# A transformer layer on eight cores: first phase cut into steps of three products, SiLU by one ScalarE function, new orders of all engines

## The diff under test

The code of the first phase is moved into the order strings. Group 0's q and k (`first`) become 18 steps of three matmuls, in the same succession as before; the ten filler matmuls (`keep_busy(5)`; each call of it in float32 shows as two) between the two halves of the first weights are gone. Two of the six q and k blocks of group 1 (`second`, EARLY = 2) become nine steps of one product over two blocks, put between the first phase, v and the first scores; the x of group 1 is loaded in three pieces into the buffer of `x_gamma2`, with no wait. v of group 0, tile 0 multiplies all high parts first and waits for the low parts of its weights last. SiLU is one ScalarE activation with the bias b1; before it was Identity with scale 0.5 and Tanh on ScalarE, and (tanh + 1) times half_z on VectorE. The ring has 6 slots, not 3. The orders of all five engines are new, with other loads first: both halves of the first weights ahead of the first x.

```diff
 SYNC_ORDER = """
-    adj.0:0 wo.0:1 xT.1:0 wo.0:2 rows.0:0 heads.0:0-1 ident.0:0 xT.2:0 wo.0:0 w1.0:2 w2.0:1 w1.0:1 heads.1:0-1 w1.0:0
-    adj.1:0 x1.0:0 ctx.0:0-1 xT.3:0 w2.0:2 w2.0:0 rows.0:1 ctx.0:2-3 x_gamma2.0:0 adj.2:0 heads.2:0-1 ctx.1:0-1 x1.1:0
...
+    qk.0:0-1 x_first.0:0 cols.0:0 qk.0:2 x_first.0:1-2 qk.0:3 v.0:0-1 x_second.1:0 v.0:2 wo.0:1 x_second.1:1-2 rows.0:0
+    wo.0:2 heads.0:0-1 adj.0:0 xT.2:0 ident.0:0 x1.0:0 w1.0:1 xT.3:0 wo.0:0 heads.1:0-1 adj.1:0 w1.0:2 ctx.0:0-1 w2.0:1
...
 TENSOR_ORDER = """
-    v.0:0-1@0,1 qk.1:0@2 scores.0:0-1@3,4,5,6 qk.1:1-5@7,0,2,3,4 probsT.0:0@7,0 qk.2:0-3@2,3,1,5 context.0:0@4
-    scores.1:0@7,6 qk.2:4@0 probsT.0:1@4,2 v.1:0-1@3,1 qk.2:5@5 v.2:0-1@7,6 context.0:1@0 probsT.1:0@2,5
-    attention_out.0:0@4 scores.1:1@3,1 context.1:0@2 qk.3:0-2@5,0,3 attention_out.0:1@1 qk.3:3-5@5,0,3 probsT.1:1@4,1
...
+    first.0:0-17 second.1:0-2 v.0:0-1@0,1 second.1:3-7 scores.0:0-1@2,3,4,5 second.1:8 qk.1:2-5@0,1,2,6 probsT.0:0@3,7
+    v.1:0@0 qk.2:0-2@1,2,6 context.0:0@4 probsT.0:1@3,5 scores.1:0-1@7,1,2,6 context.0:1@4 v.1:1@5 attention_out.0:0@3
+    qk.2:3-4@7,1 probsT.1:0@0,5 qk.2:5@4 v.2:0-1@0,2 context.1:0@6 attention_out.0:1@5 qk.3:0-5@3,7,1,4,3,5 x1T.0:0@7
+    probsT.1:1@6,1 scores.2:0-1@4,3,5,6 x1T.0:1@1 context.1:1@7 v.3:0@4 attention_out.1:0@3
+    up.0:0-11@1,0,2,7,1,0,2,7,1,0,2,7 attention_out.1:1@1 down.0:0@5 down.0:1-5 down.0:6@0 down.0:7-9 x1T.1:0-1@2,7
...
 SCALAR_ORDER = """
-    qk.0:0-5 qk.1:0 w_hi.0:1-2 exp.0:0-3 qk.1:1-4 w_hi.0:5 qk.1:5 probsT.0:0 exp.0:4-7 ctxT_hi.0:0 w_hi.0:4 qk.2:0-3
-    w_hi.0:3 qk.2:4 exp.1:0-2 qk.2:5 exp.1:3 probsT.0:1 probsT.1:0 ctxT_hi.0:1 w_hi.0:6 w_hi.0:8 exp.1:4-6 qk.3:0-2
-    ctxT_hi.1:0 exp.1:7 squares1.0:0-1 qk.3:3-5 probsT.1:1 x1T_hi.0:0-1 exp.2:0-3 ctxT_hi.1:1 silu.0:0-6 exp.2:4-5
...
+    qk_hi.0:0-3 w_hi.0:0-2 qk.0:0-5 qk.1:0 exp.0:0-3 qk.1:1-5 w_hi.0:5 probsT.0:0 exp.0:4-7 qk.2:0 ctxT_hi.0:0 qk.2:1-2
+    w_hi.0:4 probsT.0:1 w_hi.0:7 exp.1:0-3 ctxT_hi.0:1 w_hi.0:8 probsT.1:0 exp.1:4-6 squares1.0:0 qk.2:3-5 exp.1:7
+    ctxT_hi.1:0 w_hi.0:9 qk.3:0 squares1.0:1 w_hi.0:6 qk.3:1-5 probsT.1:1 x1T_hi.0:0-1 w_hi.0:11 exp.2:0-1 ctxT_hi.1:1
+    exp.2:2-3 silu.0:0-11 exp.2:4-6 squares1.1:0-1 exp.2:7 x1T_hi.1:0-1 squares2.0:0-1 ctxT_hi.2:0 silu.1:0-4 exp.3:0
+    ctxT_hi.2:1 exp.3:1-3 silu.1:5-8 squares1.2:0 silu.1:9-10 squares1.2:1 silu.1:11 x1T_hi.2:0-1 exp.3:4-7 ctxT_hi.3:0
+    silu.2:0-2 squares2.1:0-1 silu.2:3-11 ctxT_hi.3:1 squares1.3:0-1 x1T_hi.3:0-1 silu.3:0 squares2.2:0-1 silu.3:1-4
...
 VECTOR_ORDER = """
-    xT_split.1:0 v.0:0 add_adj.0:0 max.0:0 add_adj.0:1 max.0:1 xT_split.2:0 norm.0:0-1 v.0:1 w_lo.0:2 add_adj.0:2
...
+    x_first.0:0 qk_lo.0:0 consts.0:0 x_first.0:1-2 qk_lo.0:1-2 w_lo.0:0-1 x_second.1:0-1 w_lo.0:2 x_second.1:2 v.0:0-1
+    add_adj.0:0 max.0:0 add_adj.0:1 max.0:1 xT_split.2:0 norm.0:0-1 add_adj.0:2 max.0:2 add_adj.0:3 probsT.0:0 max.0:3
+    norm.0:2-3 w_lo.0:5 ctxT_lo.0:0 probsT.0:1 add_adj.1:0 max.1:0 w_hi.0:3 add_adj.1:1 max.1:1 norm.1:0 v.1:0-1
+    norm.1:1 ctxT_lo.0:1 w_hi.0:10 w_lo.0:8 add_adj.1:2-3 max.1:2 probsT.1:0 max.1:3 residual1.0:0 xT_split.3:0
+    w_lo.0:7 residual1.0:1 norm.1:2-3 w_lo.0:9 x1_scaled.0:0 ctxT_lo.1:0 x1.0:0 x1_scaled.0:1 w_lo.0:6 x1.0:1
...
-    RING = 3
+    RING = 6
     PAIRS = KD
+    EARLY = 2
...
+        def xT_staged(g):
+
+            return second_xT if g == 1 else xT[:, :, :]
+
+        second_xT = x_gamma2[:, :, :].rearrange("p t n -> p (t n)").rearrange("p (k n) -> p k n", k=KD)
...
             def load_xT(g, _):
 
-                if g == 1:
+                if g == 2:
                     sp.wait_ge(first_xT_split.sem, KD)
                 else:
-                    sp.wait_ge(xT_split.sem, xT_split.at(g - 2, 1))
+                    sp.wait_ge(xT_split.sem, xT_split.at(g - 3, 1))
                 sp.dma_start(xT[:, :, :], group(xT_d, g, k=KD)).then_inc(xT_in.sem, 16)
...
             def load_x_gamma2(g, _):
 
-                if g > 0:
+                if g == 0:
+                    sp.wait_ge(second_xT_split.sem, KD)
+                else:
                     sp.wait_ge(z_done.sem, z_done.at(g - 1, TILES))
                 sp.dma_start(x_gamma2[:, :, :], group(x_d, g, k=TILES)).then_inc(x_gamma2_in.sem, 16)
...
-            def load_first_xT(k):
-                sp.dma_start(xT[:, k, :], group(xT_d, 0, k=KD)[:, k, :]).then_inc(first_xT_in[k].sem, 16)
-
-            sp.dma_start(stage[:, 0, 0:D], watt_d[0:P, 0:D]).then_inc(first_qk_in[0].sem, 16)
-            load_first_xT(0)
-            sp.dma_start(stage[:, 0, D : 2 * D], watt_d[0:P, D : 2 * D]).then_inc(first_qk_in[1].sem, 16)
-            for k in range(1, KD):
-                sp.dma_start(stage[:, k, 0 : 2 * D], watt_d[k * P : (k + 1) * P, 0 : 2 * D]).then_inc(qk_in[k].sem, 16)
-                load_first_xT(k)
-            sp.dma_start(cols[:, :], cols_d).then_inc(cols_in.sem, 16)
-            for k in range(KD):
+            def load_qk(_, n):
+
+                if n < 2:
+                    at = slice(n * D, (n + 1) * D)
+                    sp.dma_start(stage[:, 0, at], watt_d[0:P, at]).then_inc(first_qk_in[n].sem, 16)
+                else:
+                    k = n - 1
+                    sp.dma_start(stage[:, k, 0 : 2 * D], watt_d[k * P : (k + 1) * P, 0 : 2 * D]).then_inc(qk_in[k].sem, 16)
+
+            def load_first_xT(g, k):
+                sp.dma_start(xT_staged(g)[:, k, :], group(xT_d, g, k=KD)[:, k, :]).then_inc((first_xT_in, second_xT_in)[g][k].sem, 16)
+
+            def load_cols(_, n):
+                sp.dma_start(cols[:, :], cols_d).then_inc(cols_in.sem, 16)
+
+            def load_v(_, k):
                 sp.dma_start(stage[:, k, 2 * D : 3 * D], watt_d[k * P : (k + 1) * P, 2 * D : 3 * D]).then_inc(v_in[k].sem, 16)
+
             steps = {
+                "qk": load_qk, "x_first": load_first_xT, "x_second": load_first_xT, "cols": load_cols, "v": load_v,
...
-            def first_qk():
-
-                for k in range(KD):
-                    for m, (a, b) in enumerate(HI_LO):
-                        if m == 0:
-                            pe.wait_ge(hi_done["qk", k].sem, 1)
-                            pe.wait_ge(first_xT_hi_done.sem, k + 1)
-                        if m == 1:
-                            pe.wait_ge(first_xT_split.sem, k + 1)
-                        if m == 2:
-                            pe.wait_ge(lo_done["qk", k].sem, 1)
-                        for n in range(QK):
-                            if k == 0 and m == 0 and n == QK // 2:
-                                keep_busy(5)
-                                pe.wait_ge(hi_done["qk", 0].sem, 2)
-                            done = nc.tensor.matmul(
-                                bank("qk", 0, n)[:, 0:NT], (w_hi, w_lo)[a][:, k, tokens(n)], (xT_hi, xT_lo)[b][:, k, :],
-                                start=k == 0 and m == 0, stop=k == KD - 1 and m == 2,
-                            )
-                            if k == KD - 1 and m == 2:
-                                done.then_inc(qk_done.sem, 1)
+            def first_product(g, k, m, blocks):
+
+                hi_ready, split = (first_xT_hi_done, first_xT_split) if g == 0 else (second_xT_hi_done, second_xT_split)
+                if m == 0:
+                    pe.wait_ge(hi_ready.sem, k + 1)
+                if m == 1:
+                    pe.wait_ge(split.sem, k + 1)
+                if m == 2:
+                    pe.wait_ge(lo_done["qk", k].sem, 1)
+                a, b = HI_LO[m]
+                last = k == KD - 1 and m == 2
+                for n in blocks:
+                    done = nc.tensor.matmul(
+                        bank("qk", g, n)[:, 0:NT], (w_hi, w_lo)[a][:, k, tokens(n)], xT_parts(g)[b][:, k, :],
+                        start=k == 0 and m == 0, stop=last,
+                    )
+                    if last:
+                        done.then_inc(qk_done.sem, 1)
+
+            def first_qk(g, part):
+
+                k, m, half = part // 6, part // 2 % 3, part % 2
+                if m == 0:
+                    pe.wait_ge(hi_done["qk", k].sem, half + 1 if k == 0 else 1)
+                first_product(g, k, m, range(half * QK // 2, (half + 1) * QK // 2))
+
+            def second_qk(g, part):
+
+                k, m = divmod(part, 3)
+                if m == 0:
+                    pe.wait_ge(hi_done["qk", k].sem, 1)
+                first_product(g, k, m, range(EARLY))
 
             def project_qk(g, n):
 
-                if n == 0:
-                    pe.wait_ge(xT_split.sem, xT_split.at(g - 1, 1))
+                if g == 1 and n == EARLY:
+                    pe.wait_ge(second_xT_split.sem, KD)
+                if g > 1 and n == 0:
+                    pe.wait_ge(xT_split.sem, xT_split.at(g - 2, 1))
                 free_bank("qk", g, n)
                 product(
                     bank("qk", g, n)[:, 0:NT],
@@ -581,18 +605,31 @@
                 ).then_inc(qk_done.sem, 1)
 
             def project_v(g, t):
 ```

(85 more changed lines are left out.)

89 lines of the change are left out of this document (37 added, 52 removed).

## The program it belongs to

```python
def _L0_gnn_ref(x, attn_bias, wq, bq, ...):          # x (64, 128, 384), 8 heads of 48
    q, k, v = split_heads(x @ wq + bq), split_heads(x @ wk + bk), split_heads(x @ wv + bv)
    scores = jnp.einsum('bhqd,bhkd->bhqk', q, k) * 48 ** (-0.5) + attn_bias[:, None, :, :]
    attn = jax.nn.softmax(scores, axis=-1)
    ctx = jnp.einsum('bhij,bhjd->bhid', attn, v)
    attn_out = merge_heads(ctx) @ wo + bo
    x = _rmsnorm(x + attn_out, alpha1, gamma1)
    ff = jax.nn.silu(x @ w1 + b1) @ w2 + b2          # 384 -> 1536 -> 384
    return _rmsnorm(x + ff, alpha2, gamma2)

out = _layernorm(x + _L0_gnn_ref(x, adj, ...))
```

## Where the time went without the edit

| | before |
|---|---|
| time, median of 3 runs | 195.1 us (194.38 to 195.27) |
| profiled execution, span of the slowest core (core 7) | 193.0 us |
| spans of the eight cores in it | 190.6 to 193.0 us |
| granted TensorE clock, mean, all cores | 0.989 to 0.995 |
| TensorE (PE) busy | 182.6 us, 95% |
| VectorE (DVE) busy | 152.4 us, 79% |
| ScalarE (ACT) busy | 110.5 us, 57% |
| GpSimd (POOL) busy | 71.4 us, 37% |
| chain of waits | PE 81%, DMA 10%, SyncE's queue 3%, ACT 3%, DVE 2% |

### Its profile

The page is one execution under the profiler, slowest core; times in us unless marked ns, Lnnn a source line. Parts: engine busy times, 40 slices in busy tenths (PEclk is TensorE's granted clock), DMA queues, the critical chain, the costliest instruction groups (busy, mean ns, idle before and its releaser), DMA issues.

```text
span 193.0 us, 3909 instructions; the slowest of 8 cores (190.6 to 193.0 us)
## 1 busy us (share of the span) xinstructions
PE 182.6 (95%) x1418; PEld 176.8 (92%) x1418; DVE 152.4 (79%) x325; ACT 110.5 (57%) x323; POOL 71.4 (37%) x80
## 2 busy tenths in 40 slices
PE   7789899999999999999999999999999999999970
PEld 6688799899899999989999999999999999999960
DVE  1285589998999897996789999898577895688744
ACT  3254489982894867980576576436447325665520
POOL 2000202030705555513008962343874562574600
PEclk9999999999999999999999999999999999999996
DMA  5877699879350323006002320234203200200211
GB/s 92 225 212 218 124 279 312 264 184 320 138 149 23 111 54 90 2 15 145 0 2 56 82 80 0 59 128 109 84 3 102 82 5 0 82 3 0 82 41 41
DMA packets 12147, 19.27 MB, mean 100 GB/s; under 512 B 1504, under 2 KB 9952, under 8 KB 12128
## 3 DMA queue, kind: packets, MB, share of 16 engines
q1 hardware_dynamic: 12128, 19.02, 35.7%
HBM read 13.77 MB, written 1.57 MB: 80 GB/s over the span
## 4 chain that ended last, share of the span: by engine, by line
PE 81%; DMA 10%; SPq 3%; ACT 3%; DVE 2%; issue 1%
PE psum L515 69%; DMA stage<-w_in 4%; DMA xT<-xT_in 4%; PE psum L638 4%; PE psum L612 3%; DMA qkT_last<-qkT 2%; PE psum L564 2%; PE psum L661 1%; PE psum L622 1%; SPq L431 1%; ACT qkT L737 1%; ACT w_hi L719 1%; DVE y L1044 0%; ACT y L828 0%; DVE bn L1048 0%
## 5 line engine op out<-in xcount | busy, mean ns | idle before, releaser
L515 PE MATMUL psum<-x1T_hi,w_hi 128*128 128x256 f32 x162 | 45.5, 281 | 0.0
L515 PE MATMUL psum<-x1T_hi,w_lo 128*128 128x256 f32 x162 | 45.3, 280 | 0.0
L515 PE MATMUL psum<-x1T_lo,w_hi 128*128 128x256 f32 x162 | 45.2, 279 | 0.0
L1130 POOL TENSOR_TENSOR hT_lo<-hT,hT_hi 128x256 fp32r<-128x256 f32 x36 | 28.9, 815 | 41.4 <-DVE hT_hi L1003 41.3
L791 ACT ACTIVATE half_z<-psum,cols_scaled 128x256 f32<-128x256 f32 x48 | 22.5, 470 | 18.3 <-POOL hT_lo L1130 10.9
L515 PE MATMUL psum<-w_hi,hT_hi 128*128 128x384 f32 x96 | 32.9, 342 | 0.0
L515 PE MATMUL psum<-w_hi,hT_lo 128*128 128x384 f32 x96 | 32.3, 336 | 0.0
L515 PE MATMUL psum<-w_lo,hT_hi 128*128 128x384 f32 x96 | 32.2, 336 | 0.0
L995 DVE SCALAR_TENSOR_TENSOR hT<-hT,half_z 128x256 f32<-128x256 f32 x48 | 24.4, 525 | 9.9 <-ACT hT L795 9.7
L743 ACT ACTIVATE probs<-probs,neg_max 128x128 f32<-128x128 f32 x64 | 24.9, 392 | 11.5 <-DVE neg_max L933 11.5
L515 PEld LDWEIGHTS psum<-x1T_hi,w_hi 128*128 128x128 f32 x162 | 30.4, 187 | 0.4 <-issue 0.2
(11 more groups left out here) (113 smaller groups left out, 385.7 us busy)
## 6 DMA issues: line engine op xcount, KB each, us to landing
stage<-w_in SPq DMA_DIRECT2D x6, 768.0 KB, 9.2
probsT<-probs SPq DMA_DIRECT2D x16, 128.0 KB, 2.7
stage<-watt_in SPq DMA_DIRECT2D x8, 192.0 KB, 5.9
x<-x_in SPq DMA_DIRECT2D x4, 384.0 KB, 4.2
x_gamma<-x_in SPq DMA_DIRECT2D x4, 384.0 KB, 3.5
out<-y SPq DMA_DIRECT2D x8, 192.0 KB, 1.9
xT<-xT_in SPq DMA_DIRECT2D x3, 384.0 KB, 5.4
rows<-rows_in SPq DMA_DIRECT2D x1, 960.0 KB, 12.4
```

What stands on the lines that cost most here:

```text
L515: done = nc.tensor.matmul(out, left[a](step), right[b](step), start=first and n == 0 and m == 0, stop=last and n == len(steps) - 1 and m == 2,
L1130: nc.gpsimd.tensor_tensor(hT_lo[:, f, :], hT[:, f % RING, :], plain(hT_hi[:, f, :]), ALU.subtract).then_inc(hT_lo_by_pool.sem, 1)
```

## Measured

The edit cost 1.1% of the run time.

| | before | changed |
|---|---|---|
| time, median of 4 runs | 195.2 us | 197.3 us (197.02 to 197.49) |
| ratio | | 1.0111 (95% interval 1.0090 to 1.0132) |
| profiled execution, slowest core | 193.0 us (core 7) | 195.5 us (core 6) |
| spans of the eight cores | 190.6 to 193.0 us | 191.9 to 195.5 us |

What follows compares the result with a forecast made beforehand. The prediction took TensorE to bound the kernel, full from 40 us on. Only filled holes counted: 195.1 - 1.0 = 194.1 us, taken as 194.0, with a range of 192.3 to 196.2 us.

Steps and rivals of the forecast that it cites:

- the end of the first phase: First phase: the bytes ahead of its last piece stay the same, so it ends at about 15 us; no gain or loss counted.
- the strongest way to the other side: First phase: without 1.28 us of filler TensorE's clock halves, three or so six-matmul groups take twice as long; about 197 us.
- moved products fill holes: TensorE, 14 to 22 and 30 to 40 us: group 1 blocks and v's high parts fill most holes, 1.00 us at most.
- the forecast 1.0: TensorE's idle time to be filled: 8.00 - 7.24 us (14 to 22) plus 10.00 - 9.76 us (30 to 40).
- SiLU behind a full TensorE: ScalarE and VectorE: 20.1 us of second activation and VectorE's product go, 9 us of table loads return; no time change.
- the end: End of the kernel, from the last matmul to the store: unchanged.

## Looking back

### Why the prediction was wrong

The forecast was 194.0 us (192.3 to 196.2), a gain of 1.1; measured were 197.3, a loss of 2.1 (ratio 1.0111, 1.0090 to 1.0132).

**The main cause.** The slowdown has two main parts that experiments took up one by one, of about 1 us each in the mean over the cores; a third, of 0.6 to 1.0 us behind 45 us, was not examined, and 0.7 to 0.9 us were gained between them. (Of such a pair the first number adds up how late each matmul starts after the one before it, the second sets the work started by a given moment against that moment.) In the first phase TensorE has no work from the end of its warm-up at 4.4 us until the first x, now loaded behind both halves of the first weights, is ready at 6.1 to 6.8 us; the ten filler matmuls are gone. The clock falls to 1.2 GHz on six of the eight cores (recorded on two, told from the durations on four): 12 to 26 of the 54 matmuls run at half speed (1.48 us for six, not 0.88), and the phase ends at 15.0 us in the mean and 16.8 on the slowest core, not at 14.0 and 14.8. Removing the filler alone from the kernel before costs 1.0 us (ratio 1.0050, 1.0028 to 1.0072). The second part lies between 22 and 45 us: GpSimd's addition of bo to x now falls on VectorE's product of probs with inv_sum on five of eight cores, which then takes 2.1 us and not 0.69; on four of the five TensorE waits 1.4 to 1.6 us for it ahead of the transposes. With that addition moved back behind two weight splits the changed kernel takes 196.7 us (1.0071, 1.0037 to 1.0106), and with 12 more filler matmuls in the warm-up beside it 195.9 us (1.0047, 1.0017 to 1.0076), so the two together account for 1.4 of the 2.1 us. The longer warm-up alone brought nothing (1.0119, 1.0095 to 1.0144): its slowest core lost 2.2 us to the addition.

**The step that failed: the end of the first phase, "I leave its end at about 15 us and count nothing there".** The argument was by bytes: the same loads come before the last piece. It holds at full clock: with a longer warm-up in the changed kernel seven cores ended the phase at 14.2 us, where the mean before is 14.0. But it took the removed filler as free because it ran in a stretch that waits. The filler's worth is the clock of the matmuls behind it. The prediction had this as the strongest way to the other side, at about 197 us, and the total came out there by luck: it priced the fall at three groups of 0.88 us, 2.6 us, and the phase ends 1.0 us later in the mean and 2.0 on the slowest core; the rest of the loss was not named.

**A step that was missing: who shares time with VectorE in the softmax.** No loss was counted behind 22 us, since TensorE was nearly full there. A full TensorE says only that its inputs came in time under the old orders; new orders of VectorE and GpSimd opened waits there without any more work. Between 22 and 45 us 1.14 us more were lost in the mean. The late load of adj (VectorE waited 1.8 to 2.7 us for it on five cores) looked like the cause: with its load moved ahead and nothing else changed the time stayed (1.0114, 1.0091 to 1.0137), and the addition still fell on products of VectorE. In the changed kernel with the first loads and the filler as before and the addition moved, the earlier load brought the centre down from 1.0064 to 1.0026, with overlapping intervals.

**Right: moved products fill holes.** What TensorE lost between the end of the first phase and 22 us fell from 0.93 to 0.26 us, a gain of 0.67 (0.9 by the work started) where at most 0.76 was counted for 14 to 22 us. The other 0.24 us of the forecast 1.0, from 30 to 40 us, were a hole of the one core whose profile was read: the other seven cores of the kernel before are busy for 9.99 to 10.00 of those 10 us.

**Half right: SiLU behind a full TensorE "gives room and no time".** Seven table loads of 1.28 us came, as forecast, and the changed orders carry them: the twelve SiLU steps of group 0 stand together between two loads, and from 45 us on 0.6 to 1.0 us more are lost in the mean, which the runs do not split between SiLU and the orders. As a rule it is wrong. In the old order, SiLU alone made the kernel 5 us slower (1.0251, 1.0182 to 1.0320), though it makes ScalarE and VectorE less busy. TensorE waited 1.0 us on every core for a SiLU step that stood behind a table load: such a load is latency ahead of a step, and the sum of busy time does not show it.

**Right: the end.** From the start of the last matmul to the end 6.5 us pass before and after.

**What stays open.** With the first loads and the filler as before, the later addition and the earlier adj the changed kernel takes 195.6 us, ratio 1.0026 (0.9999 to 1.0053). The last 0.5 us are not settled, and the gain that was forecast did not come either. Up to 45 us this kernel is ahead of the one before; behind 45 us it loses 1.1 us more (4.22 and not 3.13; 1.6 by the work started). The trace shows a wait of 0.7 to 1.2 us near 47 us on four of the eight cores, for VectorE behind a late weight piece. No run moved that one. The single parts add up only roughly, because the time is that of the slowest core, and which core meets which wait differs between executions.

### What to carry to other kernels

Idle matmuls in a stretch that waits for loads are not free to remove: look at what six products cost behind them, on every core, and look at the next hole too, since with the first one filled one core fell in the second. A repair that brings nothing alone can be hidden by another wait: the longer warm-up showed its worth only once the addition was moved, since each time goes by the slowest core. A stretch in which an engine is full says nothing of how near its suppliers are; when orders change, look up each VectorE product that the critical engine waits for and see what GpSimd does at that moment. Before two activations are replaced by one that needs another table, group the steps and look at which step of TensorE waits behind each load: in an order made for the old pair the exchange cost 2.5%, whatever the busy time said. Whether it pays in a grouped order no run here shows.

### What the runs showed of the hardware

The record of the granted clock can miss a fall. On core 5 of the changed kernel the windows say 1.00 from 6 to 10 us, while six products take 1.48 us, as at the half clock of core 6. The window, with the granted clock third from the end:

```profile
6.00:10.00 4.00, 3.85 (x18) 3.88 (x19) 2.21 (x11) 0.83 (x1) 0.00 (x0) 1.00 0.96 249
```

TensorE's timeline on that core:

```profile
8.85 1.48 PE L572 MATMUL psum<-xT_hi,w_lo 128*128 128x256 f32 x6
```

So the durations of equal matmuls are the better witness. The Trainium skill, in "TensorE: Matmul & The Clock Gate", section "What's actually happening", says that the idle clock is half of the full one and that an activity monitor releases it; 1.48 against 0.88 us for six overlapped matmuls, or 0.21 against 0.12 us from start to start, agrees with the half; what releases the clock is not told by these rows.

The same hole did not cost every core the same: behind 1.7 to 2.4 us without a matmul six cores of the changed kernel ran at half speed and two did not, so one core's profile would not have shown what the filler is worth.

What GpSimd's addition holds up depends on the instruction beside it. In the kernel before it ran at the same time as two of VectorE's maxima, of one input each, which took 0.67 us each, no longer than elsewhere (0.68 in the mean); core 7:

```profile
39.37 1.84 POOL L1104 TENSOR_TENSOR x<-x,rows 128x768 f32<-128x768 f32 x1 [7.59 <-DMA x<-x_in]
39.42 1.27 DVE L933 TENSOR_REDUCE neg_max<-probs 128x4 f32<-128x512 f32 x2
```

VectorE's product of probs with inv_sum, with two inputs in SBUF, took 2.1 us and not 0.69 beside the same addition in the changed kernel. And the copies of hT to hT_hi took 0.29 us where none of GpSimd's longer instructions overlapped them and 0.64 in the mean where one did, over all cores of the changed kernel.

A change of table cost ScalarE 1.28 us, and the activation began 0.02 us after it. The Trainium skill, in "ScalarE: Activation LUTs", section "What ACT_TABLE_LOAD costs", gives about 1283 ns for the load, as here, and 1380 ns of drain on top for a switch; where SiLU alone was put into the kernel before, ScalarE's instruction ahead of a load ended at 86.21, the load ran from 86.22 to 87.50 us and the next activation started at 87.52, so no such drain shows.
